# Where the row maxima of an attention stage are turned, and which queue stacks them

### Which function is being tuned?

```python
q = jnp.einsum('btd,mdhk->mbhtk', n1, mha_wq) + mha_bq[:, None, :, None, :]
kk = jnp.einsum('btd,mdhk->mbhtk', n1, mha_wk) + mha_bk[:, None, :, None, :]
v = jnp.einsum('btd,mdhk->mbhtk', n1, mha_wv) + mha_bv[:, None, :, None, :]
scores = jnp.einsum('mbhtk,mbhsk->mbhts', q, kk) / jnp.sqrt(jnp.float32(KD))
attn = jax.nn.softmax(scores, axis=-1)      # M = 2, 16 heads, KD = 16
ctx = jnp.einsum('mbhts,mbhsk->mbthk', attn, v)
```

### Which lines change?

DVE transposes `max_parts` itself, in blocks of 32 x 32, right behind the split, from and to SBUF; the transpose on PE, the bank of PSUM and the copy on DVE go. As each block of 32 partitions is turned in its place, `max_rows` now has 128 partitions of 32 values, and one round's rows are laid into `QS` by four transfers, one for each block. `stack_max` moves from ACT to SP: for round 0 between the two halves of round 2's stack, for rounds 1 to 5 behind the stack of the round two later, for rounds 6 and 7 behind the last stack.

```diff
--- before.py
+++ after.py
@@ -164,7 +164,7 @@
         neg_max = sb("neg_max", [P, 2, NT * NJ])
         max_parts = sb("max_parts", [P, 2, 2 * NT * NJ])
         rm = region(2 * P * 4)
-        max_rows = at("max_rows", rm, [2 * NT * NJ, 2, P])
+        max_rows = at("max_rows", rm, [P, 2, 2 * NT * NJ])
         sum_wide = at("sum_wide", rm, [P, ND, P])
         denom = sb("denom", [P, NT, NJ])
 
@@ -320,8 +320,7 @@
         max_red = count("max_red", 2 * STEPS)
         max_split = count("max_split", HT)
         max_turned = count("max_turned", HT)
-        max_copied = count("max_copied", HT)
-        max_stacked = [count(f"max_stacked{s}", 16 * len(range(s, HT, 2))) for s in range(2)]
+        max_stacked = [count(f"max_stacked{s}", 16 * (P // QUAD) * len(range(s, HT, 2))) for s in range(2)]
         scored = count("scored", 2 * STEPS)
         exped = count("exped", 2 * STEPS)
         pv_done = count("pv_done", 2 * HT)
@@ -439,14 +438,26 @@
                         stack_tiles(1, slice(0, 1))
                 for j in range(1, NJ):
                     stack_tiles(1, slice(j, j + 1))
+                def stack_max(r):
+
+                    sp.wait_ge(max_turned.sem, max_turned.at(b, r + 1))
+                    dst = QS[r % RING][ROW_MAX:ROWS, :, :].rearrange("a j (n q c) -> a (j n) q c", n=NT, c=QUAD)
+                    for q in range(P // QUAD):
+                        sp.dma_start(dst[:, :, q, :].bitcast(F32), max_rows[q * QUAD:(q + 1) * QUAD, r % 2, :]).then_inc(max_stacked[r % 2].sem, 16)
+
                 for r in range(2, HT):
                     if r >= RING:
 
                         sp.wait_ge(scored.sem, scored.at(b, 2 * PER_ROUND * (r + 1 - RING)))
                     for tiles in HALF_TILES:
                         if r == 2 and tiles.start > 0:
-                            sp.wait_ge(max_stacked[0].sem, max_stacked[0].at(b, 16))
+                            stack_max(0)
+                            sp.wait_ge(max_stacked[0].sem, max_stacked[0].at(b, 16 * (P // QUAD)))
                         stack_tiles(r, tiles)
+                    if r > 2:
+                        stack_max(r - 2)
+                for r in range(HT - 2, HT):
+                    stack_max(r)
                 if after is not None:
 
                     sp.wait_ge(res2_made.sem, res2_made.at(b, 1))
@@ -684,19 +695,10 @@
                 act.activation(mprob[:, :], logits[:, 0:M], ACT.Exp, bias=small[:, 0:1],
                                accum_out=small[:, 1:2]).then_inc(probs_exp.sem, 1)
 
-                def stack_max(r):
-
-                    act.wait_ge(max_copied.sem, max_copied.at(b, r + 1))
-                    dst = QS[r % RING][ROW_MAX:ROWS, :, :].bitcast(F32)
-                    act.dma_start(dst.rearrange("a j (n c) -> a (j n) c", c=P), max_rows[:, r % 2, :]).then_inc(max_stacked[r % 2].sem, 16)
-
                 copy_values(2)
-                stack_max(0)
                 copy_values(3)
                 for s in range(STEPS + PER_ROUND):
                     r, i = s // PER_ROUND, s % PER_ROUND
-                    if i == PER_ROUND - 2 and r + 1 < HT:
-                        stack_max(r + 1)
                     if i == 4 and r >= 1:
                         act.wait_ge(pv_done.sem, pv_done.at(b, 2 * r))
                         if r >= 3:
@@ -963,12 +965,6 @@
                 for s in range(-LEAD, LAST_STEP + 1):
                     m = s + LEAD
                     g, i = m // PER_ROUND, m % PER_ROUND
-                    if i == (0 if g == 1 else 1) and 1 <= g <= HT:
-                        dve.wait_ge(max_turned.sem, max_turned.at(b, g))
-                        if g >= 3:
-                            q = (g - 3) % 2
-                            dve.wait_ge(max_stacked[q].sem, max_stacked[q].at(b, 16 * ((g - 3) // 2 + 1)))
-                        nc.vector.tensor_copy(max_rows[:, (g - 1) % 2, :], PS[0:2 * NT * NJ, 7, 0:P]).then_inc(max_copied.sem, 1)
                     if 0 < m <= 2 * NJ - EARLY_QK:
                         low_part(EARLY_QK + m - 1)
                     if m == VALUE_STEP + 2:
@@ -980,11 +976,13 @@
 
                             w = NT * NJ
                             dve.wait_ge(max_red.sem, max_red.at(b, 2 * m + 2))
-                            if g >= 2:
-                                dve.wait_ge(max_turned.sem, max_turned.at(b, g - 1))
                             linked(nc.vector.tensor_copy(max_parts[:, g % 2, 0:w].bitcast(F32R), neg_max[:, g % 2, :]))
                             nc.vector.tensor_tensor(max_parts[:, g % 2, w:2 * w].bitcast(F32R), neg_max[:, g % 2, :],
                                                     max_parts[:, g % 2, 0:w], ALU.subtract).then_inc(max_split.sem, 1)
+                            dve.wait_ge(max_split.sem, max_split.at(b, g + 1))
+                            if g >= 2:
+                                dve.wait_ge(max_stacked[g % 2].sem, max_stacked[g % 2].at(b, 16 * (P // QUAD) * (g // 2)))
+                            nc.vector.transpose(max_rows[:, g % 2, :], max_parts[:, g % 2, :]).then_inc(max_turned.sem, 1)
                     if m == ROUTE_STEP + 1:
                         softmax_shift(b, linked, 0, M, RB)
                     if m == ROUTE_STEP + 2:
@@ -1252,15 +1250,6 @@
                     pe.matmul(PS[:, SCORE_BANK + u % SCORE_BANKS, :], KS[slot][0:ROWS, j, st * P:(st + 1) * P],
                               QS[slot][0:ROWS, j, :], start=True, stop=True).then_inc(scored.sem, 1)
 
-                def turn_max(g):
-
-                    pe.wait_ge(max_split.sem, max_split.at(b, g))
-                    if g == 1:
-                        pe.wait_ge(mv_copied.sem, mv_copied.at(b, 2))
-                    if g >= 4:
-                        pe.wait_ge(cn_made.sem, cn_made.at(b, g - 3))
-                    pe.transpose(PS[0:2 * NT * NJ, 7, 0:P], max_parts[:, (g - 1) % 2, :], ident[:, :]).then_inc(max_turned.sem, 1)
-
                 def value_product(blk, half):
 
                     if not 0 <= blk < 2 * HT:
@@ -1291,8 +1280,6 @@
                                 pe.wait_ge(exped.sem, exped.at(b, 2 * STEPS))
                             project_q(after, (s - QUERY_STEP) // 2)
                     g, i = m // PER_ROUND, m % PER_ROUND
-                    if m == PER_ROUND:
-                        turn_max(1)
                     if m < STEPS and i % (2 if g < 2 else 4) == 0:
                         j = i // 2 if g < 2 else i // 2 + 1
                         pe.wait_ge(stacked[g % RING][j].sem, stacked[g % RING][j].at(b, 4 * 16 * len([r for r in range(g % RING, g + 1, RING) if r < 2 or j % 2])))
@@ -1301,7 +1288,7 @@
                             pe.wait_ge(lent_cleared.sem, lent_cleared.at(b, 2))
                             pe.wait_ge(lent_ones.sem, lent_ones.at(b, 1))
                     if 0 <= s < STEPS and s % PER_ROUND == 0:
-                        pe.wait_ge(max_stacked[r % 2].sem, max_stacked[r % 2].at(b, 16 * (r // 2 + 1)))
+                        pe.wait_ge(max_stacked[r % 2].sem, max_stacked[r % 2].at(b, 16 * (P // QUAD) * (r // 2 + 1)))
                     if s >= 2 and s % 2 == 0:
                         value_product((s - 2) // NJ - 1, (s - 2) % NJ // 2)
                     for half in range(2):
@@ -1317,13 +1304,9 @@
 
                         pe.wait_ge(sum_wide_made.sem, sum_wide_made.at(b, 1))
                         product(PS[:, ROUTE_BANK, 0:M], lambda k: sum_wide[:, k, :], lambda k: RW[:, k, :], ND).then_inc(route_done.sem, 1)
-                    if i == 0 and 2 <= g <= HT:
-                        turn_max(g)
                     if s % PER_ROUND == PER_ROUND - 2 and r >= 1:
 
                         pe.wait_ge(c_copied.sem, c_copied.at(b, r))
-                        if r + 1 <= HT:
-                            pe.wait_ge(max_copied.sem, max_copied.at(b, min(r + 2, HT)))
                         if r >= 2:
                             pe.wait_ge(cn_made.sem, cn_made.at(b, r - 1))
                         for t in range(NT):
```

### What does the profiler show before the change?

One profiled execution on the slowest core, in us unless ns is written; L12 is line 12 of the kernel. 1 busy time (PEld: TensorE's weight loads), 2 busy tenths in 40 slices (PEclk: granted clock), 3 DMA queues, 4 the chain that ended last, 5 costly groups with the idle time before them and its releaser, 6 DMA issues.

```text
span 1004.2 us, 12489 instructions
## 1 busy us (share of the span) xinstructions
PE 910.1 (91%) x4049; PEld 534.7 (53%) x4049; DVE 648.5 (65%) x1281; ACT 417.6 (42%) x789; POOL 133.1 (13%) x125
## 2 busy tenths in 40 slices
PE   5786889999999899999899899999999989999858
PEld 2635344544866544554685654554575744554425
DVE  4666697883661787885572669887383478887221
ACT  3010246766210336767221135767331035677320
POOL 7222100000420300000122300000032110000000
PEclk9888898999999999999999999999999999999969
DMA  8200287722010069650220048860220037870020
GB/s 270 56 0 1 40 112 96 83 54 74 30 67 1 27 93 122 78 86 2 86 86 0 1 83 110 104 107 3 84 85 1 0 64 112 101 86 2 1 84 22
DMA packets 42827, 63.03 MB, mean 63 GB/s; under 512 B 9704, under 2 KB 28936, under 8 KB 42760
## 3 DMA queue, kind: packets, MB, share of 16 engines
q1 hardware_dynamic: 40992, 61.64, 34.3%
q10 hardware_dynamic: 1416, 0.53, 0.2%
q0 software_dynamic: 352, 0.01, 0.0%
HBM read 25.99 MB, written 2.10 MB: 28 GB/s over the span
## 4 chain that ended last, share of the span: by engine, by line
PE 57%; issue 16%; DVE 11%; DMA 6%; POOL 4%; ACT 3%; SPq 3%; POOLq 0%; DVEq 0%; ACTq 0%
PE PS L1076 20%; PE PS L1276 11%; PE PS L1236 10%; PE PS L1252 10%; DVE neg_max L957 3%; DMA QS<-max_rows 3%; SPq L432 3%; PE PS L1349 2%; POOL rstd L516 2%; ACT PROB L715 1%; DVE nat L806 1%; PE PS L1330 1%; DMA WO<-in_L_xattn_wo 1%; DMA KS<-k_parts 1%; PE PS L1119 1%
## 5 line engine op out<-in xcount | busy, mean ns | idle before, releaser
L957 DVE TENSOR_REDUCE neg_max<-PS 128x1 f32<-128x512 f32 x512 | 321.6, 681 | 53.8 <-PE PS L1236 50.4
L715 ACT ACTIVATE PROB<-PS 128x512 f32<-128x512 f32 x512 | 272.4, 601 | 118.8 <-PE PS L1252 117.6
L1236 PE MATMUL PS<-KS,QS 96*128 96x512 f32 x384 | 176.5, 475 | 5.3 <-DVE neg_max L957 3.2
L1252 PE MATMUL PS<-QS,KS 98*128 98x512 f32 x384 | 153.0, 405 | 0.8 <-ACT PROB L715 0.8
L1276 PE MATMUL PS<-PROB,V 128*17 128x512 f32 x1024 | 135.6, 605 | 9.0 <-DMA QS<-max_rows 9.0
L1236 PEld LDWEIGHTS PS<-KS,QS 96*128 96x128 f32 x384 | 72.3, 190 | 103.7 <-DVE neg_max L957 78.0
L516 POOL TENSOR_TENSOR rstd<-var_eps,minus_half 128x2 f32<-128x2 f32 (+1 forms) x40 | 33.5, 839 | 683.7 <-DVE var_eps L795 683.7
L1252 PEld LDWEIGHTS PS<-QS,KS 98*128 98x128 f32 x384 | 73.3, 192 | 18.4 <-ACT PROB L715 8.9
L610 ACT ACTIVATE geluT<-PS 128x512 f32<-128x512 f32 x32 | 19.1, 597 | 113.5 <-PE PS L1076 113.5
L1076 PE MATMUL PS<-W,hT 128*128 128x256 f32 x256 | 56.2, 380 | 3.7 <-DVE hT L907 3.7
L1076 PE MATMUL PS<-actT,W 128*128 128x512 f32 x128 | 57.6, 608 | 1.1 <-ACT actT L647 1.1
(11 more groups left out here) (165 smaller groups left out, 1231.8 us busy)
## 6 DMA issues: line engine op xcount, KB each, us to landing
W<-in_L_xattn_w SPq DMA_DIRECT2D x8, 1024.0 KB, 8.1
QS<-q_parts SPq DMA_DIRECT2D x64, 128.0 KB, 4.7
KS<-k_parts SPq DMA_DIRECT2D x64, 128.0 KB, 4.9
QS<-q_parts SPq DMA_DIRECT2D x64, 64.0 KB, 2.3
KS<-k_parts SPq DMA_DIRECT2D x64, 64.0 KB, 2.3
QS_lent<-q_parts SPq DMA_DIRECT2D x32, 128.0 KB, 4.6
KS_lent<-k_parts SPq DMA_DIRECT2D x32, 128.0 KB, 4.7
x_in<-in_x SPq DMA_DIRECT2D x4, 512.0 KB, 3.6
```

Of the source, the lines that this page charges most:

```text
L715: act.activation(PROB[:, blk % 2, s % NJ, half, :], PS[:, SCORE_BANK + u % SCORE_BANKS, :], ACT.Exp, scale=KD ** -0.5).then_inc(exped.sem, 1)
L957: nc.vector.tensor_reduce(neg_max[:, g % 2, c:c + 1], PS[:, n % MAX_BANKS, :], AX.X, ALU.max, negate=True).then_inc(max_red.sem, 1)
L1236: pe.matmul(PS[:, n % MAX_BANKS, :], QS[slot][0:ROW_MAX, j, t * P:(t + 1) * P], KS[slot][0:ROW_MAX, j, :], start=True, stop=True).then_inc ...
L1252: pe.matmul(PS[:, SCORE_BANK + u % SCORE_BANKS, :], KS[slot][0:ROWS, j, st * P:(st + 1) * P], QS[slot][0:ROWS, j, :], start=True, stop=Tru ...
```

### What were the times without the change?

| | before |
|---|---|
| time, median of 3 (lowest to highest) | 1001.56 us (1000.68 to 1004.75) |
| profiled execution: own time, span | 1005.9 us, 1004.2 us |
| mean granted clock of TensorE | 0.969 |
| PE busy, share of the span | 910.1 us, 91% |
| DVE busy | 648.5 us, 65% |
| ACT busy | 417.6 us, 42% |
| POOL busy | 133.1 us, 13% |

### Faster or slower?

Slower: a run takes 7.7% more time than it did.

The changed kernel took 1080.92 us, the median of 4 runs, against 1003.15 us for the kernel before on the same chip: 1.0765 times its time, 95% interval 1.0715 to 1.0814. The forecast was 1069 us in a range of 1035 to 1100.

The account below looks back on a forecast made before the run. PE was taken to bound the attention stage, waiting on when SP's in-order queue lands the maxima. Terms: 4 x (7 + 8 + 4 + 5) - 28 = 68 us more, so about 1069 us, range 1035 to 1100.

Parts of the forecast that it names:

- PE would wait at round 0 of each sequence, about 7 us: Start of a sequence: four transfers go out only after round 2's first half is issued, so PE waits about 7 us.
- PE would wait at round 1 behind twelve more issues, about 8 us: Round 1: SP needs twelve more issues ahead of its four transfers, which land some 8 us after PE is ready.
- Rounds 2 to 5 would cost about 1 us each, 16 us in all: Rounds 2 to 5: eight issues, four more and the landing take about 14 us against 12.3; 4 us a sequence.
- The next input would come late, 7 us in three of four sequences: End of a sequence: input loads stand behind round 7's maxima on SP; DVE then PE wait about 7 us, 5 on average.
- 28 us would be saved: Savings in all: 8.7 us of PE transposes, 9.0 us of waits, about 10 us that PE waited for the split.
- The transposes of 8.7 us: Part of the savings: 32 PE transposes of 0.273 us go, 8.7 us.
- the 10 us that PE waited for the split: Part of the savings: PE's waits for the split of the maxima go, about 10 us.
- The 9.0 us of waits before: Part of the savings: PE's standstill until a round's maxima lie in the stack, 9.0 us in the whole program before.
- Waits put at 96 us: New PE waits over four sequences, at rounds 0, 1, 2 to 5 and the next input: 4 x (7 + 8 + 4 + 5).

### Why was the prediction right, and where its terms were off?

The main cause of the 78 us is the order of issue on SP. The row maxima that PE needs next stand behind issues of the stack that are needed later (four issues for round 0 of a sequence, twelve for round 1), and the loads of the next sequence's input stand behind the maxima of the last round. With the maxima moved ahead of the stack and the loads ahead of the last maxima, and nothing else changed, the kernel took 1007.28 us, 1.0027 times the kernel before (0.9997 to 1.0058), where the change took 1.0765 times. With the old turning on PE and one transfer, but issued in the change's order from SP, it took 1069.97 us, 66 us more than before.

- *PE would wait at round 0 of each sequence, about 7 us*: right in kind. Four transfers went out from 394.05, PE stood still 4.8 us. The term was 2 us too large.
- *PE would wait at round 1 behind twelve more issues, about 8 us*: right in kind; it was 3.7 to 4.6 us in each of the four. All waits for the maxima came to 36.2 us, where the prediction had 60 for rounds 0 and 1.
- *Rounds 2 to 5 would cost about 1 us each, 16 us in all*: this step failed. PE waited for the maxima eight times in the whole program, at round 0 and round 1 of each sequence, and never in rounds 2 to 5. The forecast had SP need 14 us for eight issues, four more and the landing, against a round of 12.3 us (by these figures 1.7 us a round, not 1). But SP, in this kernel, doesn't wait for the landing of these maxima: its eight issues of the stack before round 2's maxima ran from 413.8 to 421.6 us, it stood still until these maxima were turned at 426.34, sent them from 426.37 and needed 2.7 us for the four, 10.5 us of its time in all. PE's own waits in rounds 0 and 1 had given it time, too: with the maxima of these two rounds moved ahead and nothing else (1071.36 us), round 2's waited 6.5 us, and that once in a sequence. So the lateness was one wait, taken at the first rounds, and not a cost of every round.
- *The next input would come late, 7 us in three of four sequences*: right in kind and in length. In the second sequence DVE waited 8.5 us for it and PE 7.1 us for the embedding, 22.8 us more than before in all. The price was low: the forecast took 20 us for it, and with the loads moved ahead alone the kernel was 34 us faster (1046.79 us), with the maxima already moved 24.5 us faster (1031.82 to 1007.28 us).
- *28 us would be saved*: this term was mis-sized. The transposes of 8.7 us did go. Of the 10 us that PE waited for the split, only 4.1 us are waits of the transposes themselves in the trace before, and 5.7 us are waits of their weight loads. The 9.0 us of waits before count as saved only because the new waits for the maxima are counted whole. Against this, PE's wait for the reductions grew from 3.2 to 9.0 us, for which there was no term. So 28 us were 21.8 less 5.8, 16 us.
- *No term for the clock*: this was the larger omission. Behind each of the eleven waits of 3.7 to 7.5 us (eight for the maxima, three for the next input) PE was granted 0.50 of its clock, the 1.2 GHz level, for several microseconds of work, and the mean clock fell from 0.969 to 0.93. The same products took 24.5 us more (596.0 against 571.5). The Trainium skill, "TensorE: Matmul & The Clock Gate", Part 1, The HAM clock gate, says that the chip gates PE's clock by how busy PE has been recently; the trace agrees, with 0.50 in the 7 us behind the 4.6 us wait that ended at 414.9 us and 1.00 from 426 us on, when PE had been busy for 11 us.

So the sum came out near (68 forecast, 78 measured) with parts that offset each other, and that is in part luck. In the profiled executions the span grew by 75.2 us. Waits put at 96 us were 59.0 (36.2 for the maxima and 22.8 for the input), savings put at 28 us were 16.0, and PE's work without the transposes took 31.6 us more (22.9 us more busy in all, plus the 8.7 of the transposes), 24.5 of it in the products of the attentions. The forecast had nothing for this last part.

That another engine issues the maxima matters by order: in the kernel of 1007.28 us, too, SP issued them, four transfers a round. The Trainium skill, "DMA: Bandwidth & Descriptors", Issuing engines are not separate DMA queues, says that DMAs run on the same 16 DMA engines whoever starts them, and that starting them from several engines saves only the sequencer's own time, usually small beside the transfer. No run here tests the first part. The time of issue is no small thing in this case: with the four issued from ACT, which held it for 3.8 us at 394.7 us, PE waited 20.2 us in all for the exponentials (3.2 before) and the kernel took 1046.19 us.

Open stays in part why the kernel with both moves doesn't show the 8.7 us of the transposes as a gain. Its waits for the reductions are 5.0 us longer than before (8.2 against 3.2). That goes with the turning on DVE and not with SP's order: in the six kernels in which DVE turns the maxima these waits are 7.8 to 9.9 us, and 3.2 and 2.4 us in the two in which PE does, before and with the one transfer issued by SP. PE's waits for the split, 4.1 and 4.3 us, are found only in the latter two. The waits for the maxima are 1.7 us longer than before (10.7 against 9.0), and PE's busy time is only 1.8 us shorter (908.3 against 910.1), at a mean granted clock of 0.964 against 0.969. The profiled execution was the longest of its ten, 1012.81 us, so these few microseconds say little of the median.

### What carries over to other kernels?

A transfer moved to another engine's queue takes its place in that engine's order: list what stands ahead of it and behind it, at the pace that the trace shows behind a stack (here 1.2 to 1.3 us for many an issue, not 0.6), and put what is needed first, first. A wait removed lets the consumer run on into the next late transfer, so fix the order for all rounds, not for those that show the wait. Price a wait of several microseconds on TensorE above its length, but don't take one factor for it: moving the input's loads took 22 us from PE's wait for the embedding either way, and was worth 34 us of time while the maxima were late and 24.5 us when they no longer were.

### What was not expected of the hardware?

- Behind a wait of 4.6 us, PE ran at a granted clock of 0.50 for 7 us and more (414.9 to past 422) although it was busy all the time; eight value products took 1.91 us in place of 1.05.
- The issue of one transfer of the same 128 KB took 0.59 to 0.64 us on SP for the first three behind a pause (398.53 to 400.46 us after the change) and 1.15 to 1.38 us for five of the next nine (0.59 to 0.97 for the others); the longest of the stacks took 1.93 us. With the four small ones issued from ACT, they took 3.8 us at 394.69 us, while SP was issuing its stack, and 2.6 us at 414.27 us.
- Four transfers of 128-byte rows in place of one of 512-byte rows added 4,288 packets under 512 B (13,992 against 9,704) with no visible effect on the waits for the maxima (36.2 us with four, 37.3 with one, both issued by SP in the change's order).
